# Six attention layers and a gated network: the wait for a layer's rows at tile 20, and other places of the steps and warm products

**Trace summary.** The page is one execution under the profiler, slowest core; times in us unless marked ns, Lnnn a source line. Parts: engine busy times, 40 slices in busy tenths (PEclk is TensorE's granted clock), DMA queues, the critical chain, the costliest instruction groups (busy, mean ns, idle before and its releaser), DMA issues.

```text
span 488.3 us, 17374 instructions; the slowest of 8 cores (482.9 to 488.3 us)
## 1 busy us (share of the span) xinstructions
PE 424.2 (87%) x6919; PEld 243.8 (50%) x6919; DVE 383.3 (78%) x1058; ACT 357.8 (73%) x989; POOL 221.9 (45%) x487
## 2 busy tenths in 40 slices
PE   6978998888998889998789998889998899979987
PEld 4623555523555523556424555434466344438876
DVE  5869985699984799885799875799974899985552
ACT  3679994599994599983699973699874799944341
POOL 4844566343565344565444465314475363551100
PEclk9989999999999999999999999999999999997999
DMA  4442500113000121000130000130021100000000
GB/s 92 140 132 65 194 9 12 27 26 82 3 15 9 26 61 45 3 18 9 28 84 18 3 19 11 27 97 3 3 85 34 26 15 3 3 1 2 1 11 12
DMA packets 26624, 17.78 MB, mean 36 GB/s; under 512 B 21784, under 2 KB 23204, under 8 KB 26160
## 3 DMA queue, kind: packets, MB, share of 16 engines
q1 hardware_dynamic: 26256, 16.61, 12.7%
q10 hardware_dynamic: 288, 0.07, 0.1%
HBM read 11.69 MB, written 0.26 MB: 24 GB/s over the span
## 4 chain that ended last, share of the span: by engine, by line
PE 25%; ACT 24%; DVE 21%; POOL 13%; issue 11%; DMA 3%; SPq 1%; ACTq 0%; POOLq 0%; DVEq 0%
ACT ex L907 21%; DVE negmax L661 13%; PE m L966 6%; POOL rstd L447 4%; PE mean L1098 2%; PE sc L1079 2%; PE sc L1137 2%; DMA row<-rows 2%; PE m L1137 2%; PE sc L1003 2%; DVE bn L601 1%; POOL rw L512 1%; PE m L1166 1%; PE sc L966 1%; POOL qf L483 1%
## 5 line engine op out<-in xcount | busy, mean ns | idle before, releaser
L907 ACT ACTIVATE ex<-sc,negmax 128x512 f32<-128x512 f32 x384 | 260.8, 727 | 19.3 <-DVE negmax L661 18.8
L661 DVE TENSOR_REDUCE negmax<-sc 128x1 f32<-128x512 f32 x384 | 244.6, 678 | 15.1 <-PE sc L1079 11.8
L1079 PE MATMUL sc<-kb,qb 96*32 96x512 bf16 x1536 | 137.0, 385 | 25.4 <-ACT ex L907 22.4
L1098 PE MATMUL mean<-ex,rw 128*32 128x512 f32 x768 | 101.2, 600 | 1.5 <-POOL rw L512 1.3
L1079 PEld LDWEIGHTS sc<-kb,qb 96*32 96x32 bf16 x1536 | 41.2, 95 | 106.6 <-ACT ex L907 88.0
L907 ACT ACTIVATION_READ_ACCUMULATOR ex<-sc,negmax 128x1 f32 x384 | 94.0, 245 | 0.0
L512 POOL TENSOR_TENSOR rw<-sel_sb,zinv 128x128 f32<-128x128 f32 x90 | 35.8, 398 | 122.7 <-DVE zinv L666 122.7
L447 POOL TENSOR_TENSOR rstd<-veps,nhalf 128x1 f32<-128x1 f32 x80 | 44.7, 560 | 82.0 <-DVE veps L610 81.6
L1021 PE MATMUL sc<-lay_sb 128*32 128x256 bf16 x460 | 27.1, 276 | 2.9 <-ACT ex L907 2.3
L859 ACT ACTIVATE kb<-m 96x512 bf16<-96x512 f32 x17 | 10.0, 590 | 26.0 <-PE m L1003 24.3
L1098 PEld LDWEIGHTS mean<-ex,rw 128*32 128x32 f32 x768 | 22.5, 110 | 11.9 <-POOL rw L512 4.2
(11 more groups left out here) (178 smaller groups left out, 709.1 us busy)
## 6 DMA issues: line engine op xcount, KB each, us to landing
qb<-qp SPq DMA_DIRECT2D x284, 16.0 KB
row<-rows SPq DMA_DIRECT2D x6, 448.0 KB, 6.1
fh_raw<-fh SPq DMA_DIRECT2D x2, 1024.0 KB, 6.1
w_sb<-w1t SPq DMA_DIRECT2D x6, 256.0 KB, 2.9
w_sb<-w2t SPq DMA_DIRECT2D x6, 256.0 KB, 3.7
g_sb<-gmat SPq DMA_DIRECT2D x1, 1024.0 KB, 7.2
wqk_sb<-wqk SPq DMA_DIRECT2D x1, 640.0 KB, 4.5
lay_sb<-lay SPq DMA_DIRECT2D x1, 576.0 KB, 5.8
```

The source lines that it names most:

```text
L661: nc.vector.tensor_reduce(negmax[:, s % RT:s % RT + 1], sc[s % NS][:, :], AX, ALU.max, negate=True).then_inc(max_ready, 1)
L907: nc.scalar.activation(ex[:, s % ET, :], sc[s % NS][:, :], ACT.Exp, bias=negmax[:, c:c + 1], accum_out=zsum[:, c:c + 1]).then_inc(exp_read ...
L1079: ins = nc.tensor.matmul(sc[s % NS][h * QS:h * QS + QS, :], qb[t % 2][:, h % 2, 2 * g + h // 2, q0:q0 + QS], kb[t % 2][:, 2 * g + h // 2, ...
L1098: ins = nc.tensor.matmul(mean[n * QS:(n + 1) * QS, :], rw[:, s % RT, :], ex[:, s % ET, :], start=(g == 0), stop=(g == NG - 1))
```

**Old kernel.**

| | before |
|---|---|
| median of 3 runs | 490.65 us (489.92 to 490.83) |
| profiled execution, its own time | 490.11 us |
| its span, slowest of 8 cores | 488.3 us (482.9 to 488.3) |
| busy: TensorE, VectorE, ScalarE, GpSimd | 87%, 78%, 73%, 45% |
| exponentials (L907), 384 of them | 260.8 us and 94.0 us for the sums |
| maxima (L661), 384 of them | 244.6 us |
| score products (L1079), 1536 of them | 137.0 us |
| warm products (L1021), into score banks and the mean's bank | 27.1 and 19.1 us |

**Computes.**

```python
rel = jnp.exp(-jnp.abs(pos[:, None] - pos[None, :]) / 16.0)
def layer(h, p):                                   # 6 layers, h: 512 x 128 per core, 16 heads of 8
    q = (h @ wq.T + bq_).reshape(bh, sl, H, DH)
    k = (h @ wk.T + bk_).reshape(bh, sl, H, DH)
    scores = jnp.einsum('blhd,bmhd->bhlm', q, k) * inv_sqrt_d
    w_avg = jax.nn.softmax(scores, axis=-1).mean(axis=1)
    new_w = jax.nn.softmax(w_avg + rel[None], axis=-1)
    sa = jnp.einsum('blm,bme->ble', new_w, h)
    h1 = _ln(h + sa, l1w, l1b)
    h2 = _ln(h1, l2w, l2b)
    ff = jax.nn.relu(h2 @ w1.T + b1_) @ w2.T + b2_
    return (_ln(h2 + ff, l3w, l3b), None)
x = x + six_layers(_layernorm(x))
x = x + gated_network(_layernorm(x))               # silu gate, two gelu stages of 512, projection to 128
```

**Modification.** VectorE and GpSimd wait for the layer's rows at tile 20 (`BT + NS` with `BT` 16 and `NS` 4) in place of tile 8, in every layer; GpSimd's sum of two of the rows moves with the wait. All places in the tables of steps (`STEPS`, `FINAL` for the last layer, `NET` for the gated network) have other numbers. So have the counts of warm products: the digits of `TILE_WARM` add up to 36 in place of 27 per layer, those of `FINAL_WARM` to 55 in place of 44. A digit counts groups of four narrow products.

```diff
 STEPS = {                       # engine, place for blocks 0, 1, 2, 3
-    "sum_last": ("PE", 4.6, 4, 3.9, 3.4), "exp_mean": ("ACT", 6.3, 6.9, 6, 14.8), "turn_mean": ("PE", 7.7, 7.3, 7, 15.2),
+    "sum_last": ("PE", 4.2, 4, 4.7, 3.5), "exp_mean": ("ACT", 6.1, 6.8, 6, 18.8), "turn_mean": ("PE", 7.5, 7.3, 7.4, 9.3),
...
-    "relu_low": ("ACT", 28.1, 28.8, 50.4, 52.7), "relu_high": ("ACT", 0.3, 4, 9.5, 85), "down": ("PE", 27.8, 27.8, 49.4, 95.5),
+    "relu_high": ("ACT", 1.8, 17.8, -0.8, 122.8), "down": ("PE", 28.1, 30.9, 59.1, 178.5),
...
-    "split_k": ("DVE", 50.1, 42.9, 109.6, 197.1), "split_q": ("POOL", 44, 103.4, 139.3, 167.2),
+    "qf": ("ACT", 38.5, 54.9, 184.1, 328.2), "split_k": ("DVE", 42.1, 60.8, 173, 253.9),
...
 WARM = {
-    "turn_mean": (2, 0, 1), "attend": (3, 0, 0), "turn2": (2, 1, 1), "up": (0, 0, 0), "down": (1, 0, 4), "turn3": (0, 4, 3),
-    "project": (0, 4, 0), "lay": (2, 0, 4), "turn_y": (0, 0), "gates": (0, 0),
+    "turn_mean": (0, 0, 2), "attend": (2, 0, 0), "turn2": (4, 4, 1), "up": (0, 0, 0), "down": (0, 2, 4), "turn3": (1, 4, 3),
+    "project": (2, 4, 4), "lay": (4, 2, 4), "turn_y": (0, 0), "gates": (0, 0),
...
-TILE_WARM = "0011223000100001110000010000000012200021000000000221000000000000"
-FINAL_WARM = "0110303212100111221103300000001100013230000000000000101020000000"
+TILE_WARM = "0001311211000100231000000100000022021231000000001301000000000000"
+FINAL_WARM = "2333113301001310211002111101000011022232000000000100000110000003"
...
@@ gpsimd
-                    if j == 2 * NS:
+                    if j == BT + NS:
                         gp.wait_ge(layer_loaded[t % 2], 48 * (t // 2) + 48)
                         nc.gpsimd.tensor_tensor(rb[:, t % 2, :], row[:, t % 2, R_B2, :], row[:, t % 2, R_FF, :], ALU.add).then_inc(rb_ready, 1)
@@ vector
-                        if j == NS * 2:
+                        if j == BT + NS:
                             dve.wait_ge(layer_loaded[t % 2], 48 * (t // 2) + 48)
                         score_max(t, j)
```

More of the change, by code:

```diff
@@ L38 @@
 STEPS = {
-    "sum_last": ("PE", 4.6, 4, 3.9, 3.4), "exp_mean": ("ACT", 6.3, 6.9, 6, 14.8), "turn_mean": ("PE", 7.7, 7.3, 7, 15.2),
-    "relative": ("DVE", 8.5, 10.1, 6.8, 7.8), "attend": ("PE", 11.5, 11, 11.3, 19), "residual": ("DVE", 13.4, 12.5, 12.7, 10.6),
[4 rows of a table removed]
-    "norm2": ("any", 22.6, 21.8, 22.5, 53.8), "token_bias": ("POOL", 23.5, 29.3, 36.6, 37.6),
-    "turn2": ("PE", 23.4, 23.3, 43.2, 43.7), "h2t": ("ACT", 24.2, 24.5, 46.3, 43.3), "up": ("PE", 24.9, 25.1, 48.1, 75.6),
-    "relu_low": ("ACT", 28.1, 28.8, 50.4, 52.7), "relu_high": ("ACT", 0.3, 4, 9.5, 85), "down": ("PE", 27.8, 27.8, 49.4, 95.5),
@@ L49 @@
-    "add": ("DVE", 29.7, 29.7, 69.2, 107), "stats3": ("DVE", 30.3, 31.6, 78.6, 116.9), "aggr3": ("DVE", 31.3, 31.6, 79.1, 156.2),
[3 rows of a table removed]
-    "split_k": ("DVE", 50.1, 42.9, 109.6, 197.1), "split_q": ("POOL", 44, 103.4, 139.3, 167.2),
-    "lay": ("PE", 48.4, 72.8, 117.4, 250.9), "lay_low": ("ACT", 60.6, 69.6, 136.2, 246.5),
-    "lay_high": ("ACT", 59.7, 85.8, 167, 266.7),
+    "sum_last": ("PE", 4.2, 4, 4.7, 3.5), "exp_mean": ("ACT", 6.1, 6.8, 6, 18.8), "turn_mean": ("PE", 7.5, 7.3, 7.4, 9.3),
+    "relative": ("DVE", 8.6, 10.8, 7.7, 16.2), "attend": ("PE", 11.4, 11.6, 10.8, 16.5),
@@ new lines @@
+    "residual": ("DVE", 12.8, 12.6, 12.6, 29.6), "stats1": ("DVE", 13.8, 13.4, 13.3, 32.4),
[6 rows of a table added]
+    "relu_high": ("ACT", 1.8, 17.8, -0.8, 122.8), "down": ("PE", 28.1, 30.9, 59.1, 178.5),
+    "add": ("DVE", 29.8, 30.9, 99.8, 167.8), "stats3": ("DVE", 29.8, 31.1, 101.3, 185.7),
[3 rows of a table added]
+    "qf": ("ACT", 38.5, 54.9, 184.1, 328.2), "split_k": ("DVE", 42.1, 60.8, 173, 253.9),
+    "split_q": ("POOL", 48.3, 78.6, 169.6, 304.1), "lay": ("PE", 50.1, 76.7, 197, 358.9),
+    "lay_low": ("ACT", 52, 79.5, 190.8, 349.6), "lay_high": ("ACT", 52.9, 115.1, 205.7, 358.7),
@@ L56 @@
 }
 FINAL = {
-    "sum_last": (4, 3.2, 3.4, 4.2), "exp_mean": (6.9, 6.4, 5.9, 7.1), "turn_mean": (6.9, 7.2, 6.7, 5.8),
-    "relative": (8.8, 8.3, 10, 8.2), "attend": (9.8, 7.4, 10.2, 6.4), "residual": (12.4, 8.9, 11.5, 11.2),
[5 rows of a table removed]
-    "relu_high": (23.3, 31.1, 87.5, 28.2), "down": (29.7, 26.9, 37, 30.7), "add": (34.7, 29, 40.5, 36),
-    "stats3": (39.9, 29.9, 40.6, 38.3), "aggr3": (40.5, 30.8, 41.2, 40.1), "spread3": (41.9, 30.9, 41.7, 42.4),
-    "power3": (38.8, 32.5, 45, 73.2), "norm3": (43.1, 33.1, 53, 44),
+    "sum_last": (4, 4.1, 3.6, 4.2), "exp_mean": (6, 6, 5, 12.1), "turn_mean": (7.7, 6.9, 6.2, 5.3),
@@ L71 @@
+    "relative": (8.6, 8.2, 10.1, 12.5), "attend": (10.5, 8.2, 9.8, 6.8), "residual": (12.2, 10.1, 12, 15.7),
[5 rows of a table added]
+    "relu_high": (27.7, 38.3, 103, 34.2), "down": (34, 27.8, 56.3, 58.9), "add": (36.9, 29.7, 40, 37.8),
+    "stats3": (36.9, 30.1, 41.5, 39.3), "aggr3": (38.3, 30.3, 44.4, 44.6), "spread3": (38.6, 31.6, 52.2, 49.8),
+    "power3": (40.4, 32.5, 63.4, 93.5), "norm3": (42.6, 34.2, 52.4, 53.9),
 }
 WARM = {
-    "turn_mean": (2, 0, 1), "attend": (3, 0, 0), "turn2": (2, 1, 1), "up": (0, 0, 0), "down": (1, 0, 4), "turn3": (0, 4, 3),
@@ L99 @@
 NET = {
[L101 to L107, removed]
+    "join": ("DVE", 0.2, 46.5, 7.4, 2), "stats_y": ("DVE", 5.3, 50.9, 4.4, 2), "aggr_y": ("DVE", 6, 52.9, 3.8, 2),
+    "spread_y": ("DVE", 6.2, 54, 4.5, 2), "power_y": ("POOL", 6.3, 136.2, 8.8, 2), "norm_y": ("DVE", 10.9, 62.8, 0.9, 2),
+    "turn_y": ("PE", 6.4, 79.4, 0.5, 1), "high_y": ("ACT", 19.1, 100.9, 0.3, 1), "low_y": ("DVE", 15, 80.4, 11.6, 1),
+    "gates": ("PE", 11.2, 108.8, 4.9, 4), "silu": ("ACT", 19.4, 171.3, 3.4, 4), "hidden": ("DVE", 22.9, 108.5, 0.1, 4),
+    "square1": ("PE", 49.9, 134, 0.7, 4), "gelu1": ("ACT", 35.7, 203.3, 14.1, 4), "parts": ("DVE", 36.4, 261.8, 1, 4),
+    "square2": ("PE", 61.6, 169.8, 6.7, 4), "gelu2": ("ACT", 100.5, 417.8, 8.2, 4), "output": ("PE", 119.6, 363.1, 5, 2),
+    "finish": ("DVE", 162.6, 426.9, 7.5, 2),
 }
```

**Predicted.** The prediction took the score-tile loop as bound by the turn of VectorE, ScalarE and TensorE. It summed 490.65 - 1.4 (moved wait) - 1 (warm products) = about 488.2 us, range 485.0 to 491.2 us.

**Outcome.** Run time stayed within half a per cent, up by 0.20%.

The kernel after takes 491.91 us (median of 20 runs) against 490.66 us for the kernel before (20 runs): the ratio is 1.0020, with a 95% interval of 1.0011 to 1.0030. It is slower by 0.2%, or about 1.0 us by the ratio.

The account below looks back on a forecast made before the run.

Parts of the forecast that it names:

- The moved wait is worth about 1.4 us: First layer, rows' wait at tile 20: the smaller of 2.1 and 488.3 - 486.9 = 1.4 us gained.
- More warm products give back about 1 us: Core 1 at 30 to 33 and 435 to 445 us: busier TensorE regains clock, up to 3 us, counted 1 us.
- The order of the steps is worth nothing: Layer ends: reordered steps counted as nothing, since each end is a chain that no row shows to shrink.
- The strongest way to the other side: Five layer ends: later steps add 0.6 us each, 3.0 us against 1.4 gained, so 492.2 us; slower had chance 0.16.

**Why the prediction was wrong.**

The main cause of the outcome is the new table of places for layers 1 to 5. It makes each of the five layer ends 1.18 us longer (23.18 to 24.36 us from the last maximum of a layer to the first of the next) and each body only 0.48 us shorter (48.48 to 48.00 us): about +5.9 and -1.9 us. With that table alone put back into the kernel after, the ends were 23.30 us, the bodies 48.46 us, and the kernel took 488.84 us, 0.9977 of the kernel before in place of 1.0020.

The steps of the prediction, in turn:

- *The moved wait is worth about 1.4 us, limited by a core that never waited for the rows.* Right, the size in part by luck. With the moved wait alone the kernel took 488.92 us against 490.93 us, a ratio of 0.9969 (0.9951 to 0.9988), and no layer end or body moved. Part of the wait returned as one of up to 1.5 us for the queries of block 1 at tile 16. The cores that start late gained nothing from it, as forecast, and the slowest core was one of them. But the 1.4 us were the difference of two cores of one execution, and the slower one of them owed it not to the wait alone: it reached its first maximum 3.1 us earlier, lost 2.6 us ahead of tile 16, and lost another 2.2 us behind the last maximum, where its clock had dropped.
- *More warm products give back about 1 us of granted clock in the tail.* The size was right, the reason not. The stretch from the last maximum to the last store fell from 54.6 to 53.6 us, but it did so on cores whose clock there had been full before as well. It came with the new tables of the last layer and the network and the warm products between the last layer's tiles: with the moved wait alone the stretch stayed at 54.6 us, and it was 53.6 us in every kernel with these three new, whichever other part was put back. No run took the three apart. Beyond it, two cores of the kernel before had a clock of 0.50 (1.2 GHz) at 440 to 445 us and took 56.9 us for this stretch, 2.3 us more than the others, and no core did so in the profiled execution after. In all profiled executions with the old tail 4 of 16 cores were 1.5 to 2.3 us longer there, with the new tail 6 of 48 were, by 1.5 us (55.1 us), so no firm gain can be read from it. The mean granted clock of the eight cores was 0.994 before and 0.999 after; with the moved wait alone it was 0.997 already.
- *The order of the steps is worth nothing, because each layer's end is a chain that no row shows to shrink.* This is the step that failed: the term was put at nothing, and the new order cost a net 0.70 us per layer (1.18 us more in the end, 0.48 us less in the body). A chain that no row shows to shrink can still grow, and nothing had been read on what stands in front of its links. The table moved block 1's down product and add and block 2's variance step from just ahead of the last maximum to just behind it. On VectorE they now stand in front of the reciprocal of the last sums, which starts 2.01 us behind the maximum in place of 1.53 us. Further back in the chain it put more in front of other links, as the table below shows.
- *The strongest way to the other side was 0.6 us more in each layer end, 492.2 us.* The mechanism was near what happened, and it was given a chance of 0.16 for all that is slower. That its total came near 491.91 us is in part luck: the ends grew by 1.18 us each, twice the forecast, and the bodies gave back 0.48 us, which the forecast left out. Of the two steps it named, the down product was part of it; the split of block 1's keys holds no step in the table below.

How one end grows can be followed on one core of the traces. Start of each step in us behind the last maximum of the second layer, on core 2:

| step | before | after | delay | what held it |
|---|---|---|---|---|
| reciprocal of the last sums (VectorE) | 1.53 | 2.01 | 0.48 | block 1's add and block 2's variance ahead of it |
| exponential of the mean (ScalarE) | 3.29 | 3.89 | 0.60 | |
| attention product of block 3 (TensorE) | 4.96 | 5.65 | 0.69 | |
| output norm of block 2 (VectorE) | 12.14 | 13.03 | 0.89 | block 3's norm between two statistics steps of block 2 |
| up products of block 3 (TensorE) | 13.20 | 14.20 | 1.00 | one more warm product behind the turn of block 2 |
| add of block 3 (VectorE) | 16.41 | 17.60 | 1.19 | last subtraction of the key split, 0.51 us beside GpSimd |
| first scores of the next layer (TensorE) | 22.73 | 23.91 | 1.18 | |

Three of the four holds were tried, each in the kernel after. With block 1's down product and add and block 2's variance step put back ahead of the last maximum the reciprocal was back at 1.53 us and the end shrank by 0.60 us, but the body grew by the same 0.60 us, and the kernel was no faster (492.96 us, 1.0037 of the kernel before). With the old warm products behind the steps the end shrank by 0.12 us. With GpSimd's split of block 2's queries moved behind the key split the end shrank by 0.18 us (a power step of block 3 moved forward with it and moved nothing on the chain). The fourth, 0.20 us at block 2's output norm, was only read, and no run moved it alone: before, VectorE ran block 3's norm between the add of block 2 and its first statistics step, which it put off by 0.13 us (0.46 us from start to start in place of 0.33 us); after, it stands between the second statistics step and the variance step, which start 0.56 us apart in place of 0.21 us. Together they make 1.1 of the 1.18 us.

The trade of 0.60 against 0.60 us also tells where the net loss of 0.70 us per layer comes from: not from the three steps that crossed the last maximum, which cost the end what they saved the body. With them put back the end is still 0.58 us longer than before (23.76 against 23.18 us), and the body 0.12 us longer (48.60 against 48.48 us). Most of the 0.58 us are the three later holds, of 0.12, 0.18 and 0.20 us; what makes the body longer stays open.

The Trainium skill, in "SBUF — State Buffer", section "Who interferes with whom", says that a VectorE instruction with two SBUF inputs contends with a GpSimd instruction that reads SBUF, and, in section "SBUF: two separate sides", that the one that starts second fully blocks. By that rule the last subtraction of block 3's key split (keys are cut into three bf16 parts) has to be longer beside GpSimd. The trace agrees in direction: it started 0.07 us behind a GpSimd subtraction and took 0.51 us, against 0.29 us with GpSimd's work moved away. It does not agree in size: the GpSimd subtraction had 0.36 us to run, and the key subtraction grew by 0.22 us only.

The Trainium skill, in "PSUM — Partial Sum Buffer", section "Engine vs sequencer instructions", calls the queues of ScalarE, VectorE and GpSimd strict FIFO. The trace agrees: the reciprocal, whose sums were ready, started behind three more VectorE operations, 0.48 us late. The last of these sums was done 1.57 us behind the maximum, and the reciprocal started at 2.01 us.

**What to carry to other kernels.**

A place in an issue order is priced by what stands in line behind it. Ahead of the first link of a serial chain only what the wait for its input hides is free; a step moved across into the chain has to be counted on both sides, as here, where three steps cost the end 0.60 us and saved the body the same 0.60 us. What was lost outright stood between later links of the chain: more warm products, a subtraction beside one of GpSimd, another block's norm. Divide both traces at a recurring instruction (here the row maxima) before looking at anything else: it separated a gain of 2.0 us, a loss of 5.9 us and a gain of 1.9 us that the two total times show as 0.2%. Where a change joins a wait with a good reason to a table of numbers without one, price the two apart; here the first alone gave 0.3% and the second took 0.4 to 0.5% away.

**What the runs showed of the hardware.**

TensorE's stop in the first layer came at one place in its stream of instructions, behind its 721st product. With the larger counts of warm products between tiles this is the first of the four warm products of tile 48, with the smaller ones the first of the four of tile 51. Five profiled executions had the larger counts: 26 of their 40 cores stopped there, for 1.0 to 3.8 us (six of eight cores of the kernel after, for 1.7 to 2.5 us). Three had the smaller ones: none of the eight cores of the kernel before stopped, three did with the moved wait alone and one in the kernel after with those counts put back, for 0.6 to 1.5 us.

What TensorE waited for stands in the record of DMA packets. Queue 8 carries packets of 16 KB of the kind "instruction". On core 6 of the kernel after one ran from 54.75 to 55.63 us; TensorE had stopped at 54.71 us and went on at 57.19 us. The DMA queues of that core from 54 to 57.5 us (packets, MB, share of 16 engines):

```profile
q1 hardware_dynamic: 564, 0.76, 59.4%
q8 instruction: 1, 0.02, 1.6%
```

Each of the 30 stops ended 1.24 to 1.55 us behind the landing of the fifth such packet of its core. On all 64 cores of the eight profiled executions the 722nd product started at least 1.24 us behind that landing. The 30 cores that stopped had done their 721st product 0.6 us behind the landing at the latest, the 34 others 1.0 us behind it at the earliest. So TensorE waited for its own instructions. More warm products bring the 722nd product forward in time: the six cores of the kernel after had done 721 by 53.5 to 54.7 us, the three with the moved wait alone by 55.6 to 56.5 us, while the packet landed at 54.3 to 55.6 and 54.9 to 56.6 us. Cores that reached their first maximum later than 21 us got there too late to wait.

The DMA engines of the six cores of the kernel after were 0.78 to 1.02 busy from 51 to 54 us, with weights of the network and of the next layer. Whether this traffic made the packet late, no run showed. The cost of the stop on the time of the slowest core could not be measured, as the slowest cores were the late starters.
